# Transposed x copied first on VectorE, zero-fills after it on GpSimd, identity products on TensorE ahead of x

## The chip, the cores and the metric

The kernel runs on one core of a Trainium2 chip. The metric is the device time of one execution in microseconds (us): the median of the runs. Five engines work side by side, each through its own list of instructions: PE (TensorE, with its weight loads shown apart as PEld), DVE (VectorE), ACT (ScalarE), POOL (GpSimd) and SP (SyncE, which issues nearly all DMAs). They wait for one another on semaphores only.

## The reference, cut to what matters

x has 8 entries of 128 tokens by 128 channels. Four blocks follow one another; the change lies in the first one, a mixture of picked and shared experts:

```python
s_i  = relu(x @ share_wi[i]) @ share_wo[i]                 # i = 0, 1, 2, for every entry
out_a = relu(x @ expert_wi[idx]) @ expert_wo[idx]          # idx = type_idx of the entry
out_b = relu(x @ expert_wi[idx + 1]) @ expert_wo[idx + 1]
p = softmax(gate_vecs / 0.1);  wa, wb = p[type, idx], p[type, idx + 1]
expert_out = out_a * wa + out_b * wb
g = softmax(relu(gi @ gate_w1) @ gate_w2)                  # gi: first token of the four outputs
cond = expert_out * g0 + s_0 * g1 + s_1 * g2 + s_2 * g3
```

Then come a 16-head attention whose result is added to x, an adapter with a layer norm, and a block of causal 16-head attention and 8 experts of which 2 are chosen per token. All is float32.

## The kernel before, in words

The program is written out by hand: each engine has one function that lists its instructions in order, and semaphores tie them together. The middle and the end are a pipeline over the 8 entries (`for step in range(n_steps)`). Ahead of it stands the head, the part that the change touches.

SP loads x in two halves of four entries (L281, L283), with the weights of shared expert 0 behind each half (L282, L284), then two small index vectors, and once these are there (L287) the other weights. ACT issues three small loads: the types for every partition (`idx_bc`), the gate vectors (`gv`) and a bias.

POOL first builds constants: the identity matrix `ident` (L375, L376, which raises `id_done`), a causal mask and others, then it zero-fills the padded tiles `k1` (L388, 128x2048 twice) and `v2` (L390, 128x544 four times). `k1` and `v2` are first written by DVE much later (L1053, L1211), behind the semaphore `pad_done`. POOL's next work adds the bias to x (L395), and it waits for `ld_wo`.

PE waits for the identity, transposes the four entries of each half as they land (L455), and then runs `up` and `down` for a list of jobs. The first two jobs are shared experts 0 and 1 on the first four entries. Each has four hidden products of 128x512 (L477), called n0 to n7 here; one product is two matmul passes in the trace (float32), so n5 begins with pass 11 of L477. The job list then goes on with `down` (L495), the picked experts (L481, L507) and so on.

DVE scales the gate vectors' softmax: it copies the types to float (L947), takes the maximum of `gv` (L948) and subtracts it (L949); ACT takes the exponential (L796). Between these DVE copies the two transposed halves out of PSUM (L952, `xT`), raising `xT_done`. It then finishes the softmax and picks the weights (L954 to L964), writes x times the two weights (L967, `xTw`), and only then takes its share of the ReLUs (L973): ACT does the ReLU of n0, n2, ..., DVE that of n1, n3, .... All hidden products share four PSUM banks, so n4 waits for the ReLU of n0, and n5 for the ReLU of n1. DVE works strictly in its list's order, so the ReLU of n1 stands behind `xTw`.

Of the kernel before, what the change touches and what calls it, by code (L numbers as in the profile page):

```python
# [20 lines left out]
P = 128  # L21
# [9 lines left out]
def build_program(nc, x, itype, ilang, exp_wi, exp_wo, sh_wi, sh_wo, gate_vecs, gate_w1, gate_w2,  # L31
# [11 lines left out]
    GB = 4  # L43
# [3 lines left out]
    with ExitStack() as ctx:  # L47
        def sb(name, shape, dt=F32):
            return ctx.enter_context(nc.sbuf_tensor(name, shape, dt))

        def sem(name):
            return ctx.enter_context(nc.semaphore(name))

        bank = [ctx.enter_context(nc.psum_tensor(f"bank{i}", [P, 512], F32)) for i in range(8)]
# [33 lines left out]
        ident = sb("ident", [P, P])  # L88
# [9 lines left out]
        xT = sb("xT", [P, B, P])  # L98
# [73 lines left out]
        xT_psum, xT_done, xTw_done = sem("xT_psum"), sem("xT_done"), sem("xTw_done")  # L172
# [63 lines left out]
        def at_step(s):  # L236
            return [e if 0 <= e < B else None for e in (s + 1, s, s - 1, s - 2, s - 4, s - 5, s - 6)]
# [128 lines left out]
        def _(pool):  # L366
# [17 lines left out]
                            pattern=[[0, HG], [-1, P]], channel_multiplier=1).then_inc(const_done, 1)  # L384
            for e in range(NE):
                g.memset(rank[:, :, e:e + 1], float(NE - e)).then_inc(const_done, 1)
            for s in range(2):
                g.memset(k1[s][:, :, :, :], 0.0).then_inc(pad_done, 1)  # L388
            for s in range(4):
# [31 lines left out]
            for step in range(n_steps):  # L421
                _, n1, _, a, n2, c2, _ = at_step(step)
                if step == 1:
                    pool.wait_ge(ld_ffn, 80)
                    g.tensor_scalar(ca_s[:, 0:D], ca_s[:, 0:D], float(DH2) ** -0.5, None, ALU.mult).then_inc(ca_done, 1)
                if a is not None:
                    pool.wait_ge(x2_done, a + 1)
                    pool.wait_ge(ld_ad[a % 2], 96 * (a // 2 + 1))
                    if a >= 1:
                        pool.wait_ge(var_done, 2 * a - 1)  # L430
                    g.tensor_tensor(x2b[:, :], x2[:, a, :], ab2[a % 2][:, :], ALU.add).then_inc(x2b_done, 1)
                for gr_ in range(NG):
                    if n1 is not None:
                        normalise(0, n1, gr_)
                    if n2 is not None:
                        normalise(1, n2, gr_)
                    if a is not None and gr_ < 2:
                        power(gr_, var_done, 2 * a + gr_ + 1, rstd_done)
                if a is not None:
                    split(a)  # L440
                if c2 is not None:
                    power(2, varz_done, c2 + 1, rstdz_done)

                    g.tensor_tensor(acc[:, c2, :], u2[:, :], x2[:, c2, :], ALU.add).then_inc(acc_init, 1)
# [3 lines left out]
        def _(pe):  # L448
            mm = nc.tensor.matmul


            pe.wait_ge(id_done, 1)
            for b in range(B):
                pe.wait_ge(ld_x if b < GB else ld_xb, 16)
                nc.tensor.transpose(bank[6 + b // GB][:, (b % GB) * P:(b % GB + 1) * P], x_all[:, b, :],  # L455
                                    ident[:, :]).then_inc(xT_psum, 1)

            def up(k):
                job = jobs[k]
                if job[0] == "shared":  # L460
                    _, grp, i = job
                    pe.wait_ge(ld_share[i], 32)
                    pe.wait_ge(xT_done, grp + 1)
                else:
                    b = job[1]
                    pe.wait_ge(ld_exp[b % 3], 32 * (b // 3 + 1))
                    pe.wait_ge(xTw_done, 2)
                for j in range(uses[k]):
                    n = first_use[k] + j
                    if n == group_uses:  # L470
                        pe.wait_ge(relu_sem(n - 1), n // 2)
                    elif n == group_uses + 1:
                        pe.wait_ge(shared_out, NS - 1)
                    elif n >= 4:
                        pe.wait_ge(relu_sem(n), (n - (4 if n < group_uses else 2)) // 2 + 1)
                    if job[0] == "shared":
                        last = mm(hidden_bank(n)[:, :], swi[:, i, j * P:(j + 1) * P],  # L477
                                  xT[:, grp * GB:(grp + 1) * GB, :], start=True, stop=True)
                    else:
                        for c in range(FC):  # L480
                            last = mm(hidden_bank(n)[:, c * P:(c + 1) * P], ewi[b % 3][:, j, c * P:(c + 1) * P],  # L481
                                      xTw[:, j, b, :], start=True, stop=True)
                    last.then_inc(up_done, 1)

            def down(k):
                job = jobs[k]
                if job[0] == "shared":
                    _, grp, i = job
                    si = grp * NS + i
                    if si >= 2:  # L490
                        pe.wait_ge(shared_out, si - 1 if si < NS else si)
                    for c in range(FC):
                        n = first_use[k] + c
                        pe.wait_ge(relu_sem(n), n // 2 + 1)
                        last = mm(shared_bank(si)[:, :], swo[:, i, c, :], hid[n % 8][:, :],  # L495
                                  start=(c == 0), stop=(c == FC - 1))
                else:
                    b = job[1]
                    if b:
                        pe.wait_ge(expert_out, b)  # L500
                    else:
                        pe.wait_ge(xT_done, 2)
                    for j in range(2):
                        n = first_use[k] + j
                        pe.wait_ge(relu_sem(n), n // 2 + 1)
                        for c in range(FC):
                            last = mm(picked_bank(b)[:, 0:P], ewo[b % 3][:, j, c, :],  # L507
                                      hid[n % 8][:, c * P:(c + 1) * P],
                                      start=(j == 0 and c == 0), stop=(j == 1 and c == FC - 1))
                last.then_inc(down_done, 1)  # L510
# [278 lines left out]
        def _(act):  # L789
# [14 lines left out]
            def shared_evac(k):  # L804
                _, grp, i = jobs[k]
                act.wait_ge(down_done, k + 1)
                a_(sT[:, i, grp * GB:(grp + 1) * GB, :], shared_bank(grp * NS + i)[:, :],
                   ACT.Copy).then_inc(shared_out, 1)
# [124 lines left out]
        def _(dve):  # L933
            v = nc.vector
# [7 lines left out]
            def bc(ap, n):  # L942
                return ap.unsqueeze(len(ap.shape)).broadcast_to(list(ap.shape) + [n])


            dve.wait_ge(ld_bc, 32)
            v.tensor_copy(idx_f[:, :], idx_bc[:, :])  # L947
            link(v.tensor_reduce(gvm[:, :], gv[:, :, :], AX.X, ALU.max))  # L948
            v.tensor_tensor(gv[:, :, :], gv[:, :, :], bc(gvm[:, :], E), ALU.subtract).then_inc(gv_done, 1)  # L949
            for half in range(2):  # L950
                dve.wait_ge(xT_psum, GB * (half + 1))
                v.tensor_copy(xT[:, half * GB:(half + 1) * GB, :], bank[6 + half][:, :]).then_inc(xT_done, 1)  # L952
            dve.wait_ge(gv_exp, 1)
            link(v.tensor_reduce(gvm[:, :], gv[:, :, :], AX.X, ALU.add))  # L954
            link(v.reciprocal(gvm[:, :], gvm[:, :]))
# [298 lines left out]
```

## Time and profile before

| what | value |
|---|---|
| median of 3 runs | 376.84 us (376.31 to 377.21) |
| profiled execution, own time | 376.26 us |
| its span, first to last instruction | 374.3 us |
| PE busy / PE weight loads | 334.8 us (89%) / 255.5 us (68%) |
| DVE, ACT, POOL busy | 204.0 (54%), 195.6 (52%), 116.2 us (31%) |
| chain that ended last | PE 67%, DVE 16%, ACT 9%, issue 6%, DMA 1% |
| mean granted clock of TensorE | 0.977 |

The chain that ended last is followed back from the last instruction to whatever released each step. It is PE for two thirds; a microsecond that is taken from PE's start is worth something if PE waits nowhere later for something with a fixed time, such as a transfer. The profiled execution is 0.58 us below the median and 0.05 us below the fastest of the three runs.

### The profile page before, as it was taken

What the parts mean: (1) busy time and instruction counts of PE and PEld (TensorE: products, weight loads), DVE (VectorE), ACT (ScalarE), POOL (GpSimd) and SP (SyncE); (2) the same over time, 40 slices, a digit from 0 to 9 for tenths busy, and PEclk for the clock granted to TensorE, in tenths of its full rate; (3) what the DMA queues carried; (4) which work ended last, traced back from release to release, by engine and by line L of the source; (5) the groups of instructions that cost most, each with busy time, mean ns of one, the idle gap of its engine ahead of it and who ended that gap; (6) DMA issues with size and microseconds to landing.
All of it is one profiled execution on the core that took longest, in us unless ns stands there. A gap on an engine that the chain in (4) does not pass through costs nothing.

```text
span 374.3 us, 7249 instructions
## 1 busy us (share of the span) xinstructions
PE 334.8 (89%) x2372; PEld 255.5 (68%) x2372; DVE 204.0 (54%) x604; ACT 195.6 (52%) x695; POOL 116.2 (31%) x171
## 2 busy tenths in 40 slices
PE   3999899999999889897998989987989877999986
PEld 2457867566887667685886867664677755788876
DVE  4602243625153956759377595868337673643653
ACT  1221123254654537287576875956565768683341
POOL 8000200012221244255536556464343522320100
PEclk9999999999999999999999999999598999899999
DMA  4995550510024014132131321304013130000000
GB/s 125 315 324 154 181 171 4 149 55 0 2 71 155 0 27 107 26 89 43 42 67 25 93 36 34 81 24 105 2 42 66 42 66 14 2 3 14 4 14 16
DMA packets 47657, 26.12 MB, mean 70 GB/s; under 512 B 22788, under 2 KB 44164, under 8 KB 47492
## 3 DMA queue, kind: packets, MB, share of 16 engines
q1 hardware_dynamic: 47188, 25.58, 25.0%
q8 instruction: 20, 0.33, 0.4%
q14 instruction: 17, 0.14, 0.1%
q10 hardware_dynamic: 432, 0.08, 0.1%
HBM read 21.97 MB, written 3.67 MB: 69 GB/s over the span
## 4 chain that ended last, share of the span: by engine, by line
PE 67%; DVE 16%; ACT 9%; issue 6%; DMA 1%; POOL 0%; ACTq 0%; DVEq 0%
PE bank L694 7%; PE bank L573 6%; PE bank L707 6%; PE bank L477 6%; PE bank L557 6%; PE bank L495 6%; PE bank L583 5%; PE bank L607 5%; PE bank L507 4%; PE bank L481 4%; DVE negmax L1037 3%; PE bank L560 3%; ACT prob L848 3%; DVE k L1053 2%; PE bank L598 2%
## 5 line engine op out<-in xcount | busy, mean ns | idle before, releaser
L1037 DVE TENSOR_REDUCE negmax<-bank 128x4 f32<-128x512 f32 x64 | 44.1, 690 | 46.5 <-PE bank L573 24.2
L402 POOL TENSOR_TENSOR prob<-prob,rinv 128x512 f32<-128x512 f32 x32 | 33.3, 1040 | 93.3 <-DVE rinv L1043 93.2
L848 ACT ACTIVATE prob<-bank,negmax 128x128 f32<-128x128 f32 x128 | 45.0, 364 | 25.5 <-DVE negmax L1037 25.5
L857 ACT ACTIVATE probT<-bank 128x512 f32<-128x512 f32 x64 | 37.7, 594 | 6.1 <-PE bank L583 5.9
L707 PE MATMUL bank<-hid_all,xTw 128*128 128x128 f32 x256 | 35.8, 287 | 1.0 <-ACT xTw L876 1.0
L573 PE MATMUL bank<-k,q 128*128 128x256 f32 x128 | 34.0, 388 | 2.9 <-ACT prob L848 2.8
L707 PEld LDWEIGHTS bank<-hid_all,xTw 128*128 128x128 f32 x256 | 33.0, 196 | 4.5 <-issue 2.2
L694 PE MATMUL bank<-sT,hid_all 128*128 128x256 f32 x128 | 33.6, 387 | 0.3 <-ACT xTw L876 0.3
L876 ACT ACTIVATE xTw<-bank 128x512 f32<-128x512 f32 x32 | 18.8, 597 | 27.3 <-PE bank L694 17.6
L973 DVE TENSOR_SCALAR hid_all<-bank 128x512 f32<-128x512 f32 x20 | 13.8, 691 | 33.9 <-PE bank L477 17.5
L1112 DVE SCALAR_TENSOR_TENSOR sT<-bank,wtok,sT 128x128 f32<-128x128 f32 x64 | 19.5, 345 | 23.5 <-PE bank L707 23.5
L848 ACT ACTIVATE ew<-bank,negmax 128x128 f32<-128x128 f32 x64 | 22.6, 372 | 12.3 <-DVE negmax L1037 12.3
L573 PEld LDWEIGHTS bank<-k,q 128*128 128x128 f32 x128 | 22.0, 190 | 8.2 <-ACT prob L848 5.0
L848 ACT ACTIVATE sw<-bank,negmax 128x128 f32<-128x128 f32 x64 | 22.7, 376 | 8.5 <-DVE negmax L1037 8.5
L848 ACT ACTIVATION_READ_ACCUMULATOR prob<-bank,negmax 128x1 f32 x128 | 26.0, 203 | 0.0
L598 PE MATMUL bank<-probT,v 128*64 128x128 f32 x256 | 21.3, 293 | 5.1 <-DVE oT L1061 5.1
L402 POOL TENSOR_TENSOR ew<-ew,rinv 128x512 f32<-128x512 f32 x16 | 16.7, 1042 | 29.1 <-DVE rinv L1043 29.1
L477 PE MATMUL bank<-xT,sw 128*128 128x512 f32 x48 | 24.2, 650 | 1.0 <-ACT hid_all L802 0.7
L402 POOL TENSOR_TENSOR sw<-sw,rinv 128x512 f32<-128x512 f32 x16 | 16.7, 1042 | 26.8 <-DVE rinv L1043 26.8
L694 PEld LDWEIGHTS bank<-sT,hid_all 128*128 128x128 f32 x128 | 22.2, 192 | 3.6 <-ACT xTw L876 1.1
L802 ACT ACTIVATE hid_all<-bank 128x512 f32<-128x512 f32 x20 | 12.0, 599 | 22.5 <-PE bank L477 13.0
L870 ACT ACTIVATE v<-bank 128x512 f32<-128x512 f32 x16 | 9.6, 598 | 26.5 <-PE bank L560 26.5
(149 smaller groups left out, 681.4 us busy)
## 6 DMA issues: line engine op xcount, KB each, us to landing
ew<-in_L_cond_expert_wi SPq DMA_DIRECT2D x8, 512.0 KB, 3.8
ew<-in_L_cond_expert_wo SPq DMA_DIRECT2D x8, 512.0 KB, 5.3
k_dram<-pieces SPq DMA_DIRECT2D x24, 96.0 KB, 1.7
ew<-q_dram SPq DMA_DIRECT2D x24, 96.0 KB
ew<-k_dram SPq DMA_DIRECT2D x24, 96.0 KB
hid_all<-in_L_ffn_w SPq DMA_DIRECT2D x1, 1024.0 KB, 4.9
sw<-in_L_cond_share_wi SPq DMA_DIRECT2D x3, 256.0 KB, 4.6
sw<-in_L_cond_share_wo SPq DMA_DIRECT2D x3, 256.0 KB, 5.5
```

The lines of the kernel that those rows point to most:

```text
L402: g.tensor_tensor(part, part, rinv[t][b % 2][:, heads].unsqueeze(2).broadcast_to([P, HG, P]), ALU.mult).then_inc(norm_done[t], 1)
L477: last = mm(hidden_bank(n)[:, :], swi[:, i, j * P:(j + 1) * P], xT[:, grp * GB:(grp + 1) * GB, :], start=True, stop=True)
L495: last = mm(shared_bank(si)[:, :], swo[:, i, c, :], hid[n % 8][:, :], start=(c == 0), stop=(c == FC - 1))
L557: last = mm(b_proj[:, c * P:(c + 1) * P], w[:, ch * P:(ch + 1) * P], cT[:, b, :], start=True, stop=True)
L573: last = mm(b_score[0][:, c * 256:(c + 1) * 256], q1[b % 2][:, ch, :], k1[b % 2][:, ch, :, :], start=True, stop=True)
L598: last = mm(b_out1[odd * DH1:(odd + 1) * DH1, (ch % 4) * P:(ch % 4 + 1) * P], v1[b % 2][:, head * DH1:(head + 1) * DH1], probT[0][m % 2][: ...
L694: last = mm(hidden_moe(n)[:, c * GM * P:(c + 1) * GM * P], mw1[:, (e * MC + c) * P:(e * MC + c + 1) * P], zT[:, g * GM:(g + 1) * GM, :], s ...
L707: last = mm(b_moe[k % 2][:, bb * P:(bb + 1) * P], hM[k % 4][:, (c * GM + bb) * P:(c * GM + bb + 1) * P], mw2[:, e * MC + c, :], start=(c = ...
L848: last = a_(prob[t][b % 2][:, head, :], b_score[t][:, h * P:(h + 1) * P], ACT.Exp, bias=negmax[t][b % 2][:, head:head + 1], accum_out=rows ...
L857: a_(probT[t][m % 2][:, :, :], b_probT[t][:, :], ACT.Copy).then_inc(pT_done[t], 1)
L1037: v.tensor_reduce(negmax[t][b % 2][:, g * HG:(g + 1) * HG], b_score[t][:, :].rearrange("p (h k) -> p h k", h=HG), AX.X, ALU.max, negate=Tr ...
L1112: last = v.scalar_tensor_tensor(acc[:, b, :], (b_proj, b_out1)[k % 2][:, bb * P:(bb + 1) * P], wtok[:, b, e:e + 1], acc[:, b, :], op0=ALU. ...
```

## The change

Three edits, all in the head:

```diff
@@ POOL
                 g.memset(rank[:, :, e:e + 1], float(NE - e)).then_inc(const_done, 1)
+            pool.wait_ge(xTw_done, 2)
             for s in range(2):
                 g.memset(k1[s][:, :, :, :], 0.0).then_inc(pad_done, 1)
@@ PE
             pe.wait_ge(id_done, 1)
+            for _ in range(8):
+                mm(bank[4][:, 0:P], ident[:, :], ident[:, :], start=True, stop=True)
             for b in range(B):
                 pe.wait_ge(ld_x if b < GB else ld_xb, 16)
@@ DVE
+            for half in range(2):
+                dve.wait_ge(xT_psum, GB * (half + 1))
+                v.tensor_copy(xT[:, half * GB:(half + 1) * GB, :], bank[6 + half][:, :]).then_inc(xT_done, 1)
             dve.wait_ge(ld_bc, 32)
             v.tensor_copy(idx_f[:, :], idx_bc[:, :])
             link(v.tensor_reduce(gvm[:, :], gv[:, :, :], AX.X, ALU.max))
             v.tensor_tensor(gv[:, :, :], gv[:, :, :], bc(gvm[:, :], E), ALU.subtract).then_inc(gv_done, 1)
-            for half in range(2):
-                dve.wait_ge(xT_psum, GB * (half + 1))
-                v.tensor_copy(xT[:, half * GB:(half + 1) * GB, :], bank[6 + half][:, :]).then_inc(xT_done, 1)
             dve.wait_ge(gv_exp, 1)
```

The first place is DVE's list at the very start. `idx_f` and `gv` are the types and the gate vectors, `xT` the transposed x. Before:

```order
L947 CAST idx_f<-idx_bc 128x8 [waits ld_bc]
L948 TENSOR_REDUCE gvm<-gv 128x3
L949 TENSOR_TENSOR gv<-gv,gvm 128x12 [waits dve_chain]
L952 COPY xT<-bank 128x512 [waits xT_psum] x2
L954 TENSOR_REDUCE gvm<-gv 128x3 [waits gv_exp]
```

And now:

```order
L951 COPY xT<-bank 128x512 [waits xT_psum] x2
L953 CAST idx_f<-idx_bc 128x8 [waits ld_bc]
L954 TENSOR_REDUCE gvm<-gv 128x3
L955 TENSOR_TENSOR gv<-gv,gvm 128x12 [waits dve_chain]
L957 TENSOR_REDUCE gvm<-gv 128x3 [waits gv_exp]
```

The two copies stand first; the three operations that ACT's exponential waits for stand between them and the rest of the softmax, where the copies stood.

The second place is PE's list at its start; the rows with `ident,x_all` are the transposes, those with `xT,sw` the hidden products n0 to n7. Before:

```order
L455 MATMUL bank<-ident,x_all 128x128 [waits ld_x,id_done]
L455 MATMUL bank<-ident,x_all 128x128 [waits ld_x] x3
L455 MATMUL bank<-ident,x_all 128x128 [waits ld_xb] x4
L477 MATMUL bank<-xT,sw 128x512 [waits xT_done,ld_share0]
L477 MATMUL bank<-xT,sw 128x512 x3
L477 MATMUL bank<-xT,sw 128x512 [waits relu_act,xT_done,ld_share1]
L477 MATMUL bank<-xT,sw 128x512 [waits relu_dve]
```

And now:

```order
L455 MATMUL bank<-ident 128x128 [waits id_done]
L455 MATMUL bank<-ident 128x128 x7
L458 MATMUL bank<-ident,x_all 128x128 [waits ld_x] x4
L458 MATMUL bank<-ident,x_all 128x128 [waits ld_xb] x4
L480 MATMUL bank<-xT,sw 128x512 [waits xT_done,ld_share0]
L480 MATMUL bank<-xT,sw 128x512 x3
L480 MATMUL bank<-xT,sw 128x512 [waits relu_act,xT_done,ld_share1]
L480 MATMUL bank<-xT,sw 128x512 [waits relu_dve]
```

Eight products of the identity with itself stand ahead of the transposes; nobody reads their result. The waits of all that follows are the same. On POOL no instruction changes place; the first fill of `k1` now waits for `xTw_done`, with five more fills queued behind it.

## Rows read from the trace of the kernel before

**Rows 1.** Chain of waits, first 20 us: start us, length us, what.
```profile
5.36 2.17 DVE idx_f L947
...
8.48 9.07 PE bank L477 x16
```

**Rows 2.** Timeline of DVE: start, length, line, operation, tiles, count [idle before].
```profile
5.36 2.17 DVE L947 CAST idx_f<-idx_bc 128x8 f32<-128x8 int32 x1 [5.36 <-DMA gv<-in_L_cond_gate_vecs]
5.44 2.09 DVE L948 TENSOR_REDUCE gvm<-gv 128x3 f32<-128x12 f32 x1
7.57 0.17 DVE L949 TENSOR_TENSOR gv<-gv,gvm 128x12 f32<-128x12 f32 x1
7.65 1.28 DVE L952 COPY xT<-bank 128x512 f32<-128x512 f32 x2
8.85 0.15 DVE L954 TENSOR_REDUCE gvm<-gv 128x3 f32<-128x12 f32 x1
...
10.99 2.36 DVE L967 TENSOR_TENSOR xTw<-xT,wab 128x1024 f32<-128x1024 f32 x2
13.26 0.68 DVE L973 TENSOR_SCALAR hid_all<-bank 128x512 f32<-128x512 f32 x1
```

**Rows 3.** Timeline of POOL, first 12 us.
```profile
1.18 0.29 POOL L376 TENSOR_SCALAR_AFFINE_SELECT ident<-ident 128x128 f32<-128x128 f32 x1 [0.25 <-POOL ident L375]
...
3.47 3.54 POOL L388 MEMSET k<- 128x2048 f32 x2
6.95 2.04 POOL L390 MEMSET v<- 128x544 f32 x4
```

**Rows 4.** Timeline of PE: the transposes of both halves of x.
```profile
5.30 1.09 PE L455 MATMUL bank<-ident,x_all 128*128 128x128 f32 x4 [5.30 <-DMA x_all<-in_x]
7.04 1.11 PE L455 MATMUL bank<-ident,x_all 128*128 128x128 f32 x4 [0.66 <-DMA x_all<-in_x]
```

**Rows 5.** Timeline of PE's weight loads: those of passes 5, 6, 11 and 12.
```profile
11.18 0.34 PEld L477 LDWEIGHTS bank<-xT,sw 128*128 128x128 f32 x1 [0.52 <-issue]
12.03 0.34 PEld L477 LDWEIGHTS bank<-xT,sw 128*128 128x128 f32 x1 [0.52 <-issue]
...
14.39 0.19 PEld L477 LDWEIGHTS bank<-xT,sw 128*128 128x128 f32 x1 [0.24 <-issue]
14.82 0.19 PEld L477 LDWEIGHTS bank<-xT,sw 128*128 128x128 f32 x1 [0.24 <-issue]
```

**Rows 6.** Line L284, second weights of shared expert 0: timeline row, and time to landing.
```profile
2.26 0.51 SPq L284 DMA_DIRECT2D sw<-in_L_cond_share_wo  x1
...
DMA to landing us min/median/max: 5.5/5.5/5.5
```

**Rows 7.** The same for line L311, second weights of shared expert 1.
```profile
8.24 0.43 SPq L311 DMA_DIRECT2D sw<-in_L_cond_share_wo  x1
...
DMA to landing us min/median/max: 3.1/3.1/3.1
```

**Rows 8.** Timeline of ACT: the exponential of the gate vectors.
```profile
7.77 0.21 ACT L796 ACTIVATE gv<-gv 128x12 f32<-128x12 f32 x1 [4.33 <-DVE gv L949]
```

**Rows 9.** Waits of PE, 5 to 110 us, longest: total us, times, longest.
```profile
PE bank L455 <- DMA x_all<-in_x: 6.0, 2, 5.3
```

**Rows 10.** Stretches of 5 us: busy PE, PEld, DVE, ACT, POOL; granted clock; DMA.
```profile
280.00:285.00 5.00, 4.46 (x30) 3.58 (x31) 3.33 (x13) 3.07 (x15) 1.55 (x2) 0.71 0.57 118
285.00:290.00 5.00, 4.15 (x46) 3.10 (x43) 3.31 (x12) 2.62 (x13) 1.83 (x3) 0.95 0.02 5
```

**Rows 11.** Timeline of PE: later places around falls and a rise of its clock.
```profile
267.63 0.48 PE L629 MATMUL bank<-ident,eT 128*128 128x128 f32 x1
268.31 3.72 PE L607 MATMUL bank<-wo_s,oT 128*128 128x128 f32 x16 [0.21 <-DVE oT L1061]
...
272.73 0.27 PE L672 MATMUL bank<-ident,eT 128*128 128x128 f32 x1
...
280.54 0.39 PE L641 MATMUL bank<-causal,ident_bf 128*128 128x512 bf16 x1 [1.21 <-ACT sw L848]
```

## The prediction

> **What bounds the kernel now.** I read the chain of waits first. In the head it goes through a DMA, then through DVE's little cast of the types, the copy of the transposed x, and from 8.48 us on through PE's hidden products [rows 1]. The reader is to see there that a cast of eight numbers stands on the chain with 2.17 us. Then I read DVE's and POOL's timelines side by side [rows 2, 3]: the cast starts at 5.36 and ends at 7.53, while POOL zero-fills `k1` from 3.47 to 7.01 and `v2` behind it; the `k1` fills are half of 3.54, so 1.77 us each. The first half of x was transposed at 5.30 + 1.09 = 6.39 [rows 4], so its copy starts 7.65 - 6.39 = 1.26 us late. The list of PE's waits tells whether an earlier PE is worth anything: between 5 and 110 us no DMA but x is in it [rows 9], and the transfers for the later experts are issued when PE has done with the earlier ones, so they move along with it. What is gained on PE by the end of n7 I carry to the end of the span at full size.
>
> The weight loads give PE's clock: while passes 5 and 6 are loaded they are 12.03 - 11.18 = 0.85 us apart, later 14.82 - 14.39 = 0.43 [rows 5]. So PE ran at 1.2 GHz until about 12.4 and at 2.4 GHz after, and it rose after some 3.9 us of products from 8.48.
>
> **Where PE is caught next.** Pass 11 (n5) is loaded at 14.39 and runs from 14.82, when the pass before it is through [rows 5]. It needs DVE's ReLU of n1, which ended at 13.26 + 0.68 = 13.94 [rows 2], though n1 itself was long done: the ReLU stood behind `xTw`. So the slack is 0.45 us at the load. This is the point on which all hangs, since the change speeds PE up to here and moves DVE's list too.
>
> **The change part by part.** *Copies first, fills later.* The first copy no longer stands behind the cast. PE's first product then waits for the later of its weights, 2.26 + 5.5 = 7.76 [rows 6], and its own second transposes, which the trace ends at 8.15 and which let the next instruction in some 0.25 earlier: 7.9 to 8.15, taken as 8.0 instead of 8.48. That is 0.48 us at the start of n0, and the second weights of shared expert 1, there at 8.24 + 3.1 = 11.34 [rows 7], don't come into it: n4 would be due at 8.0 + 8 x 0.43 = 11.4 at the earliest.
>
> But DVE's chain to the ReLU of n1 gets longer. Before, cast, maximum, subtraction and ACT's exponential were over at 7.98 [rows 8], beside the wait for x and the copies, so they cost the chain nothing; now they stand between the second copy and the rest. Their price: 0.08 from the cast's start to that of the maximum, 0.15 for such a reduction, 0.04 to the next, 0.17 for the subtraction, 0.03 to ACT, 0.21 for the exponential, 0.04 back: 0.72 us [rows 2, 8]. The cast itself has no undisturbed row; it lies between the 0.08 and its held 2.17, and I take 0.08, because POOL now stands at its wait while DVE does this. Against the 0.72 stands an earlier second copy. It ended at 7.65 + 1.28 = 8.93. Now it starts 0.03 behind the transposes and takes 0.68.
> - If those run at 1.2 GHz as before: 8.15 + 0.03 + 0.68 = 8.86, so 0.07 earlier, and the ReLU of n1 comes 0.72 - 0.07 = 0.65 later, at 14.59.
> - If PE is at 2.4 GHz by then: a lone transpose takes 0.48 at one and 0.27 at the other rate [rows 11]; four at the lower took 1.11, so three steps of 0.21, which become 0.105, and four take 0.27 + 0.32 = 0.59. The copy then ends at 7.04 + 0.59 + 0.03 + 0.68 = 8.34, 0.59 earlier, and the ReLU comes 0.72 - 0.59 = 0.13 later, at 14.07.
>
> Add 0.07 to PE's load and 0.03 to the pass: pass 11 at 14.69 or 14.17, against 14.82. The gain is 0.13 or 0.65 us, whatever PE had won before it. n7 needs the ReLU of n3, 0.68 behind that of n1, and is due 1.7 us after n5: no new wait.
>
> *Identity products.* Eight products are 16 passes of 128 columns; sixteen such passes took 3.72 us at the lower clock [rows 11]. They start when `ident` is there, 1.18 + 0.29 = 1.47 [rows 3], and end at about 5.2, just before the first half of x is seen at 5.30. Should they end some tenths late, nothing is lost, as the second half is seen at 7.04 only. In return PE has some 3.6 us of products behind it at 5.2, close to the 3.9 after which it rose before, and to the 3.7 from 268.31 on, behind which the lone transpose at 272.73 ran at the higher rate [rows 11]. I therefore hold it likelier than not that the clock rises early. Whether it is still up at 8.0 matters little, because pass 11 waits for DVE either way: at 2.4 GHz from 8.0 on, PE is through with pass 10 at 12.3 and waits 1.9 us; at 1.2 GHz to 12.4 it would come at about 14.6.
>
> *POOL's fills* now run from about 13.5 for 3.54 + 2.04 = 5.6 us, to 19.1. Their first user, DVE's copy of k, comes behind all the jobs of the first four entries and the first projections, and POOL's next instruction waits for a transfer that is issued only behind the fourth expert's: nothing there. Beside them DVE does ReLUs out of PSUM; the copies out of PSUM took the usual 0.68 beside the fills of `v2` [rows 2, 3], so I cost it at nothing.
>
> **Sum.** Profiled execution 376.26 - 0.65 = 375.6, or - 0.13 = 376.1. It lies 0.58 below the median of 376.84. If the runs differ in when the clock rises in the head (I can't see this in one trace), the new kernel loses most of that difference, as pass 11 hangs on DVE; if they differ later, it keeps it. I predict 375.8, between the two sums and nearer the fast one.
>
> **The rivals.** *The clock doesn't rise early* (the change doesn't do what it says). PE rests for 0.1, 0.66 and some 0.3 us between identity, transposes and n0, and transposes are short. Then only the 0.13 are left, up to the 0.48 at the start where the clock rises late: 376.84 less that is 376.4 to 376.7. 24%.
>
> *Slower: the clock falls in the new wait.* If PE is at 2.4 GHz from 8.0 on, it idles 1.9 us ahead of pass 11. Late in the kernel the clock fell soon after an idle time of 1.21 us [rows 11]; the granted clock of the next stretches, 0.71 and 0.95 of 5 us, makes 1.45 + 0.25 = 1.7 us of lost time [rows 10]. Then 376.26 - 0.65 + 1.7 = 377.3. It decides if the wait exceeds some 1.2 us; against it speaks that PE is only so early where the clock never falls between 5 and 12. The Trainium skill says in TensorE: Matmul & The Clock Gate, section "HAM oscillation — how this bites in real kernels", that a TensorE which idles between bursts is throttled again and starts the next burst cold; by that rule this case would be the likely one; the late rows agree with the rule, but the head has no such row. 12%.
>
> *Slower: the fills hold DVE.* The cast shows that a fill can hold a DVE instruction for 2.17 us. If the ReLU of n1 is held by one `k1` fill (1.77), pass 11 comes at 14.17 + 1.77 = 15.94, and the time is 376.26 + 1.1 = 377.4. The copies' 0.68 speaks against it. 4%.
>
> *The late falls of the clock move.* A head that is 0.65 us shorter shifts the late waits, such as that ahead of 280.54 [rows 11]; one fall of 1.7 us less gives 374, one more 377.3. 8%, half of it to each side.
>
> **How the numbers follow.** The forecast has 52%: 375.5 to 376.3. Within 0.2% is 0.75 us, about what a measurement of this kernel can tell from no change, so faster means below 376.09. Faster: 0.42 of the forecast and 0.04 of the late falls, 0.46. Same: the other 0.10, the 0.24 of the first rival and some 0.05 of the two above that end below 377.6, 0.39. Slower: 0.15. The range, 374.9 to 377.4, holds the forecast, the first rival and most of the two that end above before.
>
> **What would show it.** In the changed profile: cast of some 0.1 us behind the second copy; n0 at about 8.0; weight loads 0.43 apart before 12 us; pass 11 ahead of which PE waits for the ReLU of n1, ending at 14.1; from n5 on all as before, 0.65 earlier. Wrong would be: loads 0.85 apart up to 12 us (first rival), 0.85 apart behind pass 11 (second), a ReLU of over 1 us (third), or a PE that waits for a transfer behind n7.

## The result, and the profile after

The changed kernel takes 374.43 us (median of 20 executions, 372.69 to 375.45), the kernel before 376.98 (20 executions, 372.27 to 378.11): a ratio of 0.9949 with a 95% interval of 0.9926 to 0.9972. That is 0.3 to 0.7% faster, though the fastest single execution of the two sets (372.27) is one of before. The forecast was 375.8 for 376.84, a ratio of 0.9972: the right sign, and about half of the size. The profiled execution of the change took 375.35 us, 0.91 less than that of before.

DVE's timeline of the changed kernel, answering to [rows 2] (columns as there):

```profile
5.97 0.69 DVE L951 COPY xT<-bank 128x512 f32<-128x512 f32 x1 [5.97 <-PE bank L458]
7.63 0.69 DVE L951 COPY xT<-bank 128x512 f32<-128x512 f32 x1 [0.97 <-PE bank L458]
8.24 0.16 DVE L953 CAST idx_f<-idx_bc 128x8 f32<-128x8 int32 x1
8.31 0.16 DVE L954 TENSOR_REDUCE gvm<-gv 128x3 f32<-128x12 f32 x1
8.50 0.17 DVE L955 TENSOR_TENSOR gv<-gv,gvm 128x12 f32<-128x12 f32 x1
8.95 0.17 DVE L957 TENSOR_REDUCE gvm<-gv 128x3 f32<-128x12 f32 x1 [0.28 <-ACT gv L799]
...
11.10 2.36 DVE L970 TENSOR_TENSOR xTw<-xT,wab 128x1024 f32<-128x1024 f32 x2
...
13.37 1.28 DVE L976 TENSOR_SCALAR hid_all<-bank 128x512 f32<-128x512 f32 x2
```

The cast has gone from 2.17 to 0.16 us. From its start to the reduction behind the exponential it is 8.95 - 8.24 = 0.71 us (0.72 in the forecast), and the ReLUs of n1 and n3 start at 13.37 (13.39).

PE's timeline of the changed kernel, answering to [rows 4]:

```profile
1.52 3.78 PE L455 MATMUL bank<-ident 128*128 128x128 f32 x16 [1.52 <-POOL ident L376]
5.10 0.83 PE L458 MATMUL bank<-ident,x_all 128*128 128x128 f32 x4
6.94 0.66 PE L458 MATMUL bank<-ident,x_all 128*128 128x128 f32 x4 [1.01 <-DMA x_all<-in_x]
7.71 4.65 PE L480 MATMUL bank<-xT,sw 128*128 128x512 f32 x10
14.11 2.84 PE L480 MATMUL bank<-xT,sw 128*128 128x512 f32 x6 [1.75 <-DVE hid_all L976]
16.79 3.60 PE L498 MATMUL bank<-hid_all,sw 128*128 128x512 f32 x8
```

And two neighbouring weight loads of the first hidden products, answering to [rows 5]:

```profile
8.24 0.19 PEld L480 LDWEIGHTS bank<-xT,sw 128*128 128x128 f32 x1 [0.24 <-issue]
8.67 0.19 PEld L480 LDWEIGHTS bank<-xT,sw 128*128 128x128 f32 x1 [0.24 <-issue]
```

The loads are 0.43 us apart from the start, so PE runs n0 at 2.4 GHz. It is through with ten passes at 12.36 and then waits 1.75 us for DVE's ReLU of n1; n5 starts at 14.11. The list of its waits from 5 to 110 us is now led by this one:

```profile
PE bank L480 <- DVE hid_all L976: 1.8, 1, 1.8
PE bank L563 <- ACT v L873: 1.6, 2, 0.8
PE bank L458 <- DMA x_all<-in_x: 1.0, 1, 1.0
```

The first down product, which ends the part that the change touches, starts at 16.79. In the profile of before it started at 17.39. So the trace shows 0.60 us gained in the head, and the forecast was 0.65. But 0.6 us are 0.16%, and the measured ratio says 0.5%. The experiments are about the rest.

### The profile page after: what moved, and what is told of

The parts are those of the page before. It is cut to its first block, busy times and chain, and to the rows that moved or that the text cites. A ratio compares the mean times of both kernels' runs of the same rounds, so it can differ in the third digit from the quotient of the medians.

```text
span 373.3 us, 7280 instructions
## 1 busy us (share of the span) xinstructions
PE 335.0 (90%) x2388; PEld 256.6 (69%) x2388; DVE 202.2 (54%) x604; ACT 195.3 (52%) x695; POOL 116.3 (31%) x171
## 3 DMA queue, kind: packets, MB, share of 16 engines
HBM read 21.97 MB, written 3.67 MB: 69 GB/s over the span
## 4 chain that ended last, share of the span: by engine, by line
PE 64%; DVE 17%; ACT 10%; issue 6%; DMA 1%; POOL 0%; SPq 0%; DVEq 0%; ACTq 0%
PE bank L697 7%; PE bank L576 6%; PE bank L560 6%; PE bank L710 6%; PE bank L498 6%; PE bank L610 5%; PE bank L586 4%; PE bank L480 4%; PE bank L510 4%; PE bank L484 4%; DVE negmax L1040 4%; PE bank L563 3%; ACT prob L851 3%; DVE k L1056 2%; ACT sw L851 2%
## 5 line engine op out<-in xcount | busy, mean ns | idle before, releaser
L851 ACT ACTIVATE ew<-bank,negmax 128x128 f32<-128x128 f32 x64 | 22.6, 371 | 12.3 <-DVE negmax L1040 12.3
L480 PE MATMUL bank<-xT,sw 128*128 128x512 f32 x48 | 22.6, 611 | 2.6 <-DVE hid_all L976 1.8
L1056 DVE COPY k<-bank 64x512 f32<-64x512 f32 x32 | 21.9, 684 | 2.6 <-PE bank L560 1.4
```

Of the source, the lines that this page charges most:

```text
L851: last = a_(prob[t][b % 2][:, head, :], b_score[t][:, h * P:(h + 1) * P], ACT.Exp, bias=negmax[t][b % 2][:, head:head + 1], accum_out=rows ...
L1056: last = v.tensor_copy(k1[b % 2][rows, 4 * half:4 * half + 4, odd, :], b_proj[rows, :].rearrange("p (c k) -> p c k", c=4))
```

## The experiments

Two theories for the rest. H: the head of most executions of before is worse than the one that the first trace shows. L: the later work, displaced by 0.6 us, meets fewer stretches of half clock; they differ from execution to execution (mean granted clock 0.982 to 0.995 in the 20 executions of the change). This mean tells nothing of the first low stretch: the first trace of before has a granted clock of 1.00 from 0 to 15 us, although its weight loads are 0.85 us apart until about 12.4. "First down" is the start of the first down product in the trace of a kernel.

| kernel | median us (executions) | ratio, 95% interval | first down us |
|---|---|---|---|
| before, first trace | 376.98 (20) | | 17.39 |
| whole change | 374.43 (20) | 0.9949 (0.9926 to 0.9972) | 16.79 |
| e1 no identity products | 374.79 (12) | 0.9951 (0.9924 to 0.9978) | 17.53 |
| e2 identity products alone | 377.17 (12) | 1.0000 (0.9973 to 1.0026) | 17.12 |
| e3 fills later, identity | 373.09 (6) | 0.9911 (0.9882 to 0.9941) | 16.23 |
| e4 as e3, ReLU ahead of xTw | 373.17 (7) | 0.9911 (0.9878 to 0.9945) | 14.82 |
| e5 before, again | 376.51 (10) | 0.9974 (0.9955 to 0.9994) | 19.81 |
| e6 fills later alone | 373.97 (4) | 0.9894 (0.9852 to 0.9936) | 16.59 |
| e7 copies first alone | 373.29 (6) | 0.9910 (0.9876 to 0.9944) | 17.33 |
| e8 whole change, delayed | 375.50 (4) | 0.9938 (0.9921 to 0.9955) | 17.46 |
| e9 before, more fills | 379.19 (4) | | 21.75 |
| e10 fills later alone | 374.32 (12) | 0.9950 (0.9916 to 0.9984) | 16.64 |
| e11 as e3 | 373.45 (7) | 0.9905 (0.9868 to 0.9943) | 16.55 |
| e12 as e4 | 372.75 (6) | 0.9890 (0.9847 to 0.9932) | 16.46 |

e1 to e4 ran together, e5 to e8, and e9 to e12, each beside executions of before, whose medians were 376.85, 377.70 and 376.61 us. A ratio is against those of its own group, so medians of different groups are not to be compared as they stand. e5 is before against itself and comes out at 0.9974, an interval that misses 1: differences of 0.3% between two rows decide nothing here.

**e1, without the identity products:**

```diff
-            for _ in range(8):
-                mm(bank[4][:, 0:P], ident[:, :], ident[:, :], start=True, stop=True)
```

> Copies first and fills later, without the identity products. If the early clock is due to the identity products (my theory), the weight loads are 0.85 us apart up to about 12.4 us again, the second copy ends at about 8.86, DVE's ReLU of n1 at 14.6, and n5 starts at 14.6 to 14.7 instead of 14.82 before and 14.14 with all three edits: 0.1 to 0.2 us of gain in the head, and the median stays within 0.2% of the kernel before. Rival: the reordered copies alone bring the gain; then n5 starts at about 14.1 and the time is that of the whole change, 0.5% under before.

The head came out as my theory had it (loads 0.85 us apart up to about 12.3, n5 at 14.85), and the time did not: 0.5% under before, as much as the whole change, with a head that is 0.14 us later than that of before's first trace. So that trace does not stand for before.

**e2, the identity products alone** (the four lines on PE, nothing else).

> Identity products alone; DVE's and POOL's lists as before, so the cast is held by the fills again until about 7.5 us. My theory: DVE's list is what n5 waits for, and as it was before it is even shorter than in the change (ReLU of n1 done at 13.94), so n5 starts at 14.0 to 14.1, with PE idle for some 1.5 us ahead of it, and the time is within 0.2% of the whole change (0.4 to 0.6% under before). Rival: freeing the first copy from the held cast is worth something by itself; then this kernel lies at least 0.2% above the whole change.

n5 was loaded at 14.14, near the forecast, and the profiled execution took 374.67; but the median is that of before. The rival holds: freeing the first copy from the held cast is worth something by itself. Here too the fills held the cast in the trace, for 1.85 us:

```profile
5.68 1.85 DVE L949 CAST idx_f<-idx_bc 128x8 f32<-128x8 int32 x1 [5.68 <-DMA gv<-in_L_cond_gate_vecs]
```

It ends at 7.53, as in the first trace of before. The clock was up for the transposes and fell again: passes at 0.85 us from 8.5 to about 11.9.

**e3, DVE's old order, with fills later and identity products:**

```diff
+            pool.wait_ge(xTw_done, 2)
             for s in range(2):
                 g.memset(k1[s][:, :, :, :], 0.0).then_inc(pad_done, 1)
...
+            for _ in range(8):
+                mm(bank[4][:, 0:P], ident[:, :], ident[:, :], start=True, stop=True)
```

> Fills later and identity products, but DVE's list as before: cast, maximum and subtraction ahead of the copies, no longer held by the fills. My theory: these 0.3 us lie beside the wait for x, the exponential beside the copies, so the 0.72 us that the change put between the second copy and the rest of the softmax go: ReLU of n1 done at 13.4, n5 at about 13.45 instead of 14.14, 0.7 us (0.19%) under the whole change. Rival (the cast is held by something else than the fills): cast of about 2 us again, and no gain over the whole change.

As expected: cast 0.17 us at 5.27, n5 at 13.55, first down 0.56 earlier than in the whole change. The ratio, 0.9911, lies below that of the whole change, but the intervals touch.

**e4, ReLUs of n1 and n3 ahead of xTw:**

```diff
             for k in range(group_jobs):
                 relus(k)
+                if k == 0:
+                    dve.wait_ge(xT_done, 2)
+                    for j in range(2):
+                        v.tensor_tensor(xTw[:, j, :, :], xT[:, :, :], bc(wab[:, j, :], P), ALU.mult).then_inc(xTw_done, 1)
```

> As e3_gates_first, and DVE does its ReLUs of n1 and n3 ahead of the two multiplications that write xTw (2.36 us, first needed at about 20 us). My theory: n5 then waits neither for DVE nor for the clock, only n4 for the weights of shared expert 1 at about 11.2 us; n5 starts at 12.1 to 12.2, 2.0 us under the whole change in the head, 372.4 against its 374.4 if the rest stays (0.5%). Rival: the late ReLUs or xTw become the new wait (xTw done at about 15, the picked expert 0 waits): then less than 1 us of it is left. Second rival: the late falls of the clock are redistributed by the shift and the total differs from the head's gain by a multiple of 1.7 us.

The head went as the theory says; PE's timeline of e4 has no wait for DVE left among the 16 passes:

```profile
7.75 7.24 PE L480 MATMUL bank<-xT,sw 128*128 128x512 f32 x16
14.82 3.60 PE L498 MATMUL bank<-hid_all,sw 128*128 128x512 f32 x8
```

First down 1.41 us earlier than in e3, and the same median. Here the second rival shows itself: mean granted clock 0.972 to 0.991 in e4's executions, 0.986 to 0.995 in e3's. When both ran again (e12 and e11, below), the two had the same clocks, 0.982 to 0.995.

**e5, before again**, not a byte changed.

> The kernel before, unchanged, for a second trace of it and the mean granted clock of each of its executions. By the profiled executions the head gives only 0.6 us, yet the median fell by 2.5. Theory H: in most executions of before the clock rises in the head about 3 us later than at the 12.4 us of its first trace; then a trace at about 377.6 us shows weight loads 0.85 us apart until about 15, n5 at about 16, and the late half-rate stretches are not more than in the change. Theory L: the head is as in the first trace, and executions at 377.6 us have more or longer late stretches at half rate, so a lower mean granted clock (under 0.977).

The profiled execution took 377.57 us with a mean granted clock of 0.991, more than the 0.977 of the first trace at 376.26. Its DVE, POOL and PE timelines:

```profile
5.33 3.67 DVE L947 CAST idx_f<-idx_bc 128x8 f32<-128x8 int32 x1 [5.33 <-DMA gv<-in_L_cond_gate_vecs]
5.41 3.60 DVE L948 TENSOR_REDUCE gvm<-gv 128x3 f32<-128x12 f32 x1
9.04 0.17 DVE L949 TENSOR_TENSOR gv<-gv,gvm 128x12 f32<-128x12 f32 x1
9.13 1.28 DVE L952 COPY xT<-bank 128x512 f32<-128x512 f32 x2
...
14.74 0.68 DVE L973 TENSOR_SCALAR hid_all<-bank 128x512 f32<-128x512 f32 x1
```

```profile
3.47 3.55 POOL L388 MEMSET k<- 128x2048 f32 x2
6.95 2.02 POOL L390 MEMSET v<- 128x544 f32 x4
```

```profile
7.06 1.11 PE L455 MATMUL bank<-ident,x_all 128*128 128x128 f32 x4 [0.71 <-DMA x_all<-in_x]
9.96 10.01 PE L477 MATMUL bank<-xT,sw 128*128 128x512 f32 x16 [1.78 <-DVE xT L952]
19.81 3.60 PE L495 MATMUL bank<-hid_all,sw 128*128 128x512 f32 x8
```

The cast ends at 9.00, with the last fill (8.97). In [rows 2, 3] it ended at 7.53, behind the first of the four fills of `v2`, which by itself is this row (it ends at 7.50):

```profile
6.95 0.55 POOL L390 MEMSET v<- 128x544 f32 x1
```

n0 therefore starts at 9.96 and not at 8.48, and since PE is at 1.2 GHz for its first passes either way, the lower rate lasts longer too (loads 0.85 us apart until 15.2): first down 19.81, 2.42 us later than in the first trace and 3.02 later than in the change. This is theory H, though by a held cast and not by the clock alone, and L's low mean clock is absent.

**e6, the fills later alone** (one line, `pool.wait_ge(xTw_done, 2)`).

> Fills later alone; DVE's and PE's lists as before. The cast takes 0.17 us, the copies start at about 6.5 and 8.2, n0 at about 8.1, ReLU of n1 done at about 13.9 or earlier. Theory H: the clock's rise depends on when n0 starts; an n0 at 8.1 instead of 8.5 is then enough, as it was without the identity products, and the time is about 374.5 (0.6% under before). Rival: it was the order of DVE's list that mattered; then this stays within 0.2% of before.

DVE's cast and PE's hidden products in e6:

```profile
5.34 0.17 DVE L948 CAST idx_f<-idx_bc 128x8 f32<-128x8 int32 x1 [5.34 <-DMA gv<-in_L_cond_gate_vecs]
```

```profile
7.91 8.85 PE L478 MATMUL bank<-xT,sw 128*128 128x512 f32 x16
16.59 3.60 PE L496 MATMUL bank<-hid_all,sw 128*128 128x512 f32 x8
```

The cast took 0.17 us, n0 started at 7.91, n5 at 13.91; first down 16.59 is earlier than in the whole change, since cast and exponential lie beside the wait for x again. Ratio 0.9894; repeated in e10: 0.9950. One line gives at least what the three edits give.

**e7, the copies first alone.**

> Copies first alone; fills and PE as before. The first copy starts at about 6.5, the second at 8.2 beside the fills of v2; n0 at about 8.1; the cast at about 8.9 may be held by the last fill for at most 0.2 us; n5 at 14.7 to 15.0. Theory H: n0 is as early as with the fills moved, so the time is again 374.5 to 375 (0.5% under before). Rival: fills beside DVE's work are what costs (cast and copies held, or multiplications stretched), then within 0.2% of before.

DVE's timeline of e7; POOL's fills ran from 3.47 to 8.98 as before:

```profile
6.41 0.69 DVE L948 COPY xT<-bank 128x512 f32<-128x512 f32 x1 [6.41 <-PE bank L455]
8.16 0.69 DVE L948 COPY xT<-bank 128x512 f32<-128x512 f32 x1 [1.06 <-PE bank L455]
8.77 0.23 DVE L950 CAST idx_f<-idx_bc 128x8 f32<-128x8 int32 x1
```

The copies out of PSUM take 0.69 us beside the fills, the same as without; the cast comes when the fills are nearly over and loses less than 0.1. The ratio, 0.9910, is again that of the whole change or better: either of the two edits cures the fault.

**e8, the whole change, delayed:** behind the `up` of job 1

```diff
+                if k == 1:
+                    for _ in range(3):
+                        mm(bank[6][:, 0:P], ident[:, :], ident[:, :], start=True, stop=True)
```

> The whole change, and behind n7 three more products of the identity (6 passes of 128 columns, 0.64 us at 2.4 GHz), so that all from the first down product on stands about where it stood in the first trace of before (17.39 against 16.79). Theory H: the head's gain less 0.64 us is left, 375.1 for the whole change's 374.4, 0.4 to 0.5% under before. Theory L: what the change gained beyond 0.65 us came from where the later work stands in time; then the time goes back to about 377.

375.50, 0.6% under its own group's before (377.70), with first down at 17.46, about where before's first trace had it (17.39). The time did not go back to that of before: L falls as the explanation of the gain, as far as one displacement and four executions can tell. The delay itself arrives in full: the traces of e8 and of the change have the same later falls of the clock, all between 260 and 290 us, and their spans are 374.0 and 373.3 us for first downs of 17.46 and 16.79.

**e9, before with four more fills:**

```diff
+            for s in range(4):
+                g.memset(scrap[:, s, :], 0.0).then_inc(scrap_done, 1)
             for s in range(4):
                 g.memset(v2[s][:, :], 0.0).then_inc(pad_done, 1)
```

> The kernel before with four more fills (128x544 in bfloat16, of a tile that nobody reads) between those of k1 and those of v2, some 2.1 us. Theory: the cast is held until POOL's fills are through (3.67 us in the second trace of before, to 9.0) or until a gap between two of them that it happens to get (2.17 in the first); with the longer row of fills it ends at up to 11.1, so n0 starts up to 2.1 us later, at 12.0 at the latest, and the median is 0.5 to 2.1 us above before; the first x copy waits although x is there at 6.4. Rival: the cast is held by the k1 fills alone (they end at 7.0 as before) or by something that is no fill; then cast, n0 and time stay as before.

DVE and POOL in e9:

```profile
5.49 5.46 DVE L951 CAST idx_f<-idx_bc 128x8 f32<-128x8 int32 x1 [5.49 <-DMA gv<-in_L_cond_gate_vecs]
```

```profile
3.47 3.55 POOL L390 MEMSET k<- 128x2048 f32 x2
6.95 2.02 POOL L392 MEMSET scrap<- 128x544 bf16 x4
8.90 2.01 POOL L394 MEMSET v<- 128x544 f32 x4
```

```profile
11.90 10.01 PE L481 MATMUL bank<-xT,sw 128*128 128x512 f32 x16 [3.60 <-DVE xT L956]
```

Fills that are 1.95 us longer hold the cast to 10.95, 1.95 later than in e5; n0 starts at 11.90. Three of the four executions took 378.84 to 380.24 us, the fourth 372.58, so no ratio is given. The median lies 2.6 us above that of before, more than the 0.5 to 2.1 that were expected. I take it that in the fourth execution the cast got through early, but it has no trace.

Whether the head's time arrives at the end can be read where later falls are alike. The traces of e3, e5 and e9 have two such falls each, near 130 and near 320 us (granted clock 0.83 over 10 us, or spread over two such stretches), and 1.00 elsewhere. Their spans, in this order:

```profile
core 0: 371.9 us, clock 0.991
core 0: 375.6 us, clock 0.991
core 0: 377.5 us, clock 0.991
```

Their first downs are 16.23, 19.81 and 21.75: 3.6 and 1.9 us between the heads are 3.7 and 1.9 us at the end. So a long hold costs the whole kernel what it costs the head, and the falls have no part in it.

**e10 to e12, e6, e3 and e4 again, on one chip.**

> Fills later alone, again, beside the next two on one chip. Cast 0.17 us, n5 at about 13.9, 1.0 to 1.1% under before. If the identity products are worth something with DVE's old order, the next kernel (the same with them) lies below this one: by what the profiles show in the head (first down product at 16.23 with, 16.59 without) 0.36 us, 0.1%.

> Fills later and identity products, DVE's old order, again: 0.1% under the one without the identity products by the head, and 0.15% under the whole change (first down product 16.23 against 16.79). Rival: the difference between the two drowns in the late half-rate stretches, which differ from execution to execution by up to 3 us.

> As the last, with the ReLUs of n1 and n3 ahead of xTw, again. In the head it is 1.4 us earlier (first down product 14.82 against 16.23), so 0.35 to 0.4% under the last kernel if the late stretches stay; its last median (373.17) was no lower than the other's (373.09). If that repeats, the head's gain is lost again later, in more stretches at half rate.

0.9950, 0.9905 and 0.9890: the order that was expected, with intervals that overlap. e10 reached half of the 1.0 to 1.1% that were expected, and e12 lies about 0.2% under e11, not 0.35 to 0.4%. The three traces have nearly the same head (16.64, 16.55, 16.46), for two reasons. In e11 the identity products did not bring the early clock; its weight loads:

```profile
8.75 0.34 PEld L480 LDWEIGHTS bank<-xT,sw 128*128 128x128 f32 x1 [0.52 <-issue]
9.61 0.34 PEld L480 LDWEIGHTS bank<-xT,sw 128*128 128x128 f32 x1 [0.52 <-issue]
10.43 0.19 PEld L480 LDWEIGHTS bank<-xT,sw 128*128 128x128 f32 x1 [0.48 <-issue]
10.86 0.19 PEld L480 LDWEIGHTS bank<-xT,sw 128*128 128x128 f32 x1 [0.24 <-issue]
```

In e12 it was the same, and the second half of x came 0.7 us late:

```profile
7.73 1.12 PE L458 MATMUL bank<-ident,x_all 128*128 128x128 f32 x4 [1.54 <-DMA x_all<-in_x]
8.64 7.98 PE L480 MATMUL bank<-xT,sw 128*128 128x512 f32 x16
```

e4 and e12 are the version that beats both kernels by its head. Over 13 executions it lies 0.9 to 1.1% under before; its lead over e3 is not settled. What an earlier head is worth shows again in single traces: e4's has its falls between 250 and 290 us, about as that of the change, and lies 2.0 us under it (span 371.3 against 373.3) for a first down 1.97 earlier.

## Why the prediction was right, and where it was too small

- The measured ratio, put on the forecast's 376.84, is 374.9: outside the 375.5 to 376.3 of the forecast and only just at the lower end of the range. That the range still holds it is luck, for no term of the sum reached so low. The head's 0.65 us was right for the pair of traces at hand (0.60), but, by the times, not for most executions of before.
- *Copies first, fills later* was the term that was mis-sized. The forecast took 0.48 us for the start of n0, from a cast held for 2.17. The second trace of before has it held for 3.67 and n0 at 9.96; against it the change starts n0 2.25 us earlier (7.71) and the first down product 3.02 earlier. Nothing in the profile of one execution says that the 2.17 is a short hold, but [rows 2, 3] hint at it: the cast ended within the fills, not with them, so a longer hold was possible, up to 8.99. I should have bounded the cast of *before* on both sides, as I did that of the change.
- *The rival "the fills hold DVE"* was right as a mechanism and put in the wrong kernel: it is what before suffers from. The text ahead of the prediction says that engines wait for one another on semaphores only; the held cast shows that this is not so, as no semaphore stands between it and the fills.
- *Pass 11 hangs on DVE's ReLU of n1*: 14.17 forecast, 14.11 measured, PE idle 1.75 us ahead of it (1.9 forecast). The price of 0.72 for cast to exponential was 0.71.
- *Identity products*: in the profiled execution the clock rose early, as forecast. For the time this is worth nothing that these runs can tell: alone they give 1.0000, and taken out of the change they leave 0.9951 against 0.9949. With DVE's old order and the fills later, the two pairs point opposite ways: 0.9894 without and 0.9911 with them (e6, e3), then 0.9950 and 0.9905 (e10, e11), with overlapping intervals. Of the seven traces with them, two (e11, e12) had the hidden products at 1.2 GHz until after 10 us, and in a third (e2) the clock fell again: the first rival, in part of the traces.
- *The clock falls in the new wait*: it did not, in any of the traces of the change, e3 and e8 with waits of 1.75, 1.14 and 1.62 us ahead of n5, so the 1.2 us at which the forecast let it decide does not hold. In e2 the clock did fall in the head, at about 8.5, after an idle time of 1.91 us between the two groups of transposes. The Trainium skill, TensorE: Matmul & The Clock Gate, "HAM oscillation — how this bites in real kernels", tells of waits for DMA that are longer than the one ahead of n5; the forecast read it too widely when it called this case the likely one.
- *The late falls of the clock move*: in the first pair of traces one did. The stretch from 310 to 330 us, at 0.98 and 0.85 before, is at 1.00 in the change; the falls between 260 and 290 are alike. The spans differ by 1.0 us for 0.60 in the head, so about 0.4 us is left for that fall, not the 1.7 of the forecast.
- *The spread of the runs.* The forecast guessed that executions of before differ by when the clock rises in the head, and that the change would lose most of that. At a mean granted clock of 0.995 before took 374.24 and 374.26 us (beside e1 to e4), then 374.29 and 372.74 (beside e9 to e12), and the change 372.86 and 372.95; at 0.982 before mostly took 377.4 to 377.8 beside e1 to e4, once 376.05, and the change 375.35 to 375.45. So at equal mean clock the change gains 1.3 us or more over most of these executions, which a head of 0.6 cannot give and one of up to 3.0 can; one (372.74) was as fast as the change, and one (376.05) gave 0.6. How often before has the long hold is not shown: of the three traces with its lists on DVE and POOL, two have the cast end at 7.53 (the first, and e2 with the identity products) and one at 9.00.

Open is how a cast gets through between two fills in one execution and not in another, and why the later stretches at half clock differ so much between executions of one kernel. That the long hold is what most executions of before have is argued from their times, not seen in them.

## What to carry to other kernels

A tiny VectorE operation on SBUF data that waits for GpSimd's fills can hold up the whole start; take the fills out of its way, or put what others wait for ahead of it. Here one of the two was enough: the fills alone bring the first down product to 16.59, the copies alone to 17.33, both to 17.53. Before a duration from one trace is used as a price, ask what else it could have been; if it ended in the middle of what blocked it, the longer case belongs into the range. A gain on TensorE ahead of a wait for another engine is worth only what that engine's own list allows.

## What the runs showed of the hardware

A row of fills holds a cast longer than one fill. The cast arrives during the second fill and waits to the end of the sixth (3.67 us, e5), of the tenth (5.46, e9), and in two traces to the end of the third (2.17 in the first trace of before, 1.85 in e2); free of fills it takes 0.16 to 0.17. The Trainium skill says in SBUF — State Buffer, "Who interferes with whom", that, where VectorE runs in a mode with two ports, whoever of VectorE and GpSimd issues first has the shared port pair for the whole instruction and the other one is blocked. That the cast ran in such a mode no trace shows; the traces agree on the blocking, and show that the end of one fill does not yet let the waiting cast in. The Trainium skill says in the same section that copies and casts can contend when their operands meet the conditions for the modes with two ports; the 0.69 us of the copies out of PSUM beside the fills in e7 agree with that.
